# Attention 0 in fp32 lanes of 32 partitions, without the split of q and k and without the trip through DRAM

### What is the reference?

```python
def attn0(x, wq, bq, wk, bk, wv, bv, wo, bo):        # x: (4, 256, 256), normalized
    Q = (x @ wq + bq).reshape(b, s, 32, 8).transpose(0, 2, 1, 3)
    K = (x @ wk + bk).reshape(b, s, 8, 8).transpose(0, 2, 1, 3)
    V = (x @ wv + bv).reshape(b, s, 8, 8).transpose(0, 2, 1, 3)
    K_rep, V_rep = jnp.repeat(K, 4, axis=1), jnp.repeat(V, 4, axis=1)
    scores = jnp.einsum('bhqd,bhkd->bhqk', Q, K_rep) / sqrt(8)
    context = jnp.einsum('bhqk,bhkd->bhqd', softmax(scores), V_rep)
    return context.transpose(0, 2, 1, 3).reshape(b, s, 256) @ wo + bo

xn = layernorm(x)
x = x + attn0(xn) * silu(ffn0(xn))    # ffn0: dense up and down, product-key top-8 of 2048 experts, 8 heads
xn = layernorm(x)
x = x + attn1(xn) * silu(ffn1(xn))    # attn1: 16 causal heads with ALiBi; ffn1: int8 with a scale per token
```

### What was edited?

- q stays fp32 in a tile `ql`: group u of keys has the 32 partitions of lane u % 4 in half u // 4, of which each head uses 8. The four heads of a group come to partition 0 of the lane through three DMAs inside SBUF, each shifting all of `ql` by 8, 16 or 24 partitions.
- k is fp32 in a tile `kl` of the same lanes, padded with zeros through its weights, and a bias of one makes its ninth row. The split, the two DRAM tensors, the stacks, their clearing and the load of ones are gone.
- max0 and sc0 are fp32 products of 8 and 9 rows, issued in pairs for two lanes. The heads come in another order: first head 0 of each group, then head 1, and so on. Scores of a pair of heads need the maxima of 16 heads.
- The maxima of 8 heads are transposed in fp32, copied by ACT and written by DMA from SyncE's queue into the ninth row of each lane.
- v is projected apart from q and k. The order in which pv0 fills its banks is other, and so is the order of rows of wo.
- All lists of steps are new, with new banks. SyncE's list has the shifts and the maxima's DMAs among the weight loads.
- Tiles of layer 1 that lay over q, k and their parts get memory of their own.

The diff, cut:

```diff
 PE_PLAN = """
-    warm:0/0 norm0:0/0 qkv0:0/12 fold:0/34 up:0/5 up:1/0 up:2/1 up:3/2 down:0/3 downon:0 sim:0/45 sim:1/01 table:0/2 table:1/3
-    table:2/4 table:3/5 table:4/0 table:5/1 table:6/2 table:7/3 max0:0/4 max0:1/5 max0:2/4 max0:3/5 max0:4/4 max0:5/5 max0:6/4
 ...
+    warm:0/0 norm0:0/1 q0:0/2 up:0/3 k0:0/4 fold:0/50 max0:0/13 max0:1/24 max0:2/50 up:1/1 max0:3/32 up:2/4 nm0:0/5 max0:4/01
+    max0:5/32 max0:6/50 max0:7/14 up:3/3 down:0/2 downon:0 sim:0/53 nm0:1/0 table:0/1 sim:1/24 v0:0/5 max0:8/32 table:1/4 sc0:0/01
+    sc0:1/40 table:2/1 pv0:0 sc0:2/40 table:3/5 max0:9/34 pv0:1 pv0:2 max0:10/10 table:4/2 sc0:3/34 sc0:4/53 max0:11/45 max0:12/31
+    sc0:5/20 pv0:3 turnw:0/4 pv0:4 sc0:6/52 max0:13/31 max0:14/05 max0:15/43 table:5/1 nm0:2/0 pv0:5 sc0:7/50 turnh:0/2 turnh:1/4
 ...
     thirds:7
 """
 SP_PLAN = """
-    x:0 group:0 group:1 group:2 group:3 group:4 group:5 group:6 group:7 group:8 ones:0 store0:0 stack0:0 out:0
+    group:0 x:0 group:1 group:2 group:3 group:4 ql:1 ql:2 group:5 ql:3 group:6 lift0:0 lift0:1 group:7 group:8 lift0:2 lift0:3
+    out:0
 """
 
 
-PER_CALL = {"fold": 2, "sim": 2, "qkv0": 2, "max1": 2, "sc1": 2}
-STEPS = ("norm0", "up", "down", "fold", "sim", "turnw", "turnh", "table", "pick", "spread", "mix", "qkv0", "sc0", "sc1", "max0", "nm0",
+PER_CALL = {"fold": 2, "sim": 2, "max0": 2, "sc0": 2, "max1": 2, "sc1": 2}
+STEPS = ("norm0", "up", "down", "fold", "sim", "turnw", "turnh", "table", "pick", "spread", "mix", "q0", "k0", "v0", "sc0", "sc1", "max0", "nm0",
          "ctx0", "flip0", "proj0", "norm1", "kv1", "query1", "turnq", "quant", "max1", "nm1", "ctx1", "flip1", "proj1")
 
 
-def pair_of(n):
-
-    return n // 4, n % 4 // 2, n % 2
+def head0(m):
+
+    return m // KV0, m % KV0 // LANES, m % LANES
+
+
+def unit0(m):
+
+    return m // 16, 2 * (m % 16 // 8) + m % 4 // 2, m % 8 // 4, m % 2
 ...
-        qk = sb("qk", [P, DC + 1, S])
-        rest = sb("rest", [P, DC + 1, S])
-        parts = sb("parts", [P, PARTS, DC + 1, S], BF16)
-        stackq = sb("stackq", [P, H0, S], BF16)
-        stackk = sb("stackk", [P, KV0, S], BF16)
-        stackk_tail, stackq_tail = (k[CLEARED_FROM:P, :, :].rearrange("p h t -> p (h t)").bitcast(F32) for k in (stackk, stackq))
+        ql = sb("ql", [P, REP, HALVES, S])
+        kl = sb("kl", [P, HALVES, S])
         v0 = sb("v0", [P, TT, (KV0 + 1) * WIN])
         v0at = v0[:, :, 0:KV0 * WIN].rearrange("p t (g r) -> p t g r", r=WIN)[:, :, :, LEAD:LEAD + HD0]
         v0one = v0[:, :, 0:KV0 * WIN].rearrange("p t (g r) -> p t g r", r=WIN)[:, :, :, LEAD + HD0:LEAD + HD0 + 1]
-        nmax = sb("nmax", [P, TT, H0])
-        nrest = sb("nrest", [P, TT, H0])
-        nparts = sb("nparts", [P, MAX_GROUPS, TT, PARTS, GROUP_HEADS], BF16)
-        nmaxT = sb("nmaxT", [PARTS * GROUP_HEADS, MAX_GROUPS, S], BF16)
+        nmax = sb("nmax", [P, TT, REP, HALVES, LANES])
+        nmaxT = sb("nmaxT", [LANES, REP, HALVES, S])
 ...
-            def load_ones(_):
-
-                sp.wait_ge(stacks_cleared, CLEARINGS)
-                sp.dma_start(stackk[MAX_AT:P, :, :], given["ones"]).then_inc(ones_in, 16)
-
-            def store0(_):
-
-                sp.wait_ge(split_ready, 1)
-                sp.dma_start(scratchq.rearrange("a p c t -> p a c t"), parts[:, :, 0:DC, :]).then_inc(stored, 16)
-                sp.dma_start(scratchk.rearrange("a p t -> p a t"), parts[0:VD, :, DC, :]).then_inc(stored, 16)
-
-            def stack0(_):
-
-                sp.wait_ge(stored, STORED)
-                sp.wait_ge(stacks_cleared, CLEARINGS)
-                src = scratchq.rearrange("a (d h) c t -> (a d) (h c t)", d=HD0)
-                dst = stackq[0:STACKED, :, :].rearrange("r h t -> r (h t)")
-                sp.dma_start(dst, src.unsqueeze(1).broadcast_to([PARTS * HD0, PARTS, src.shape[1]])).then_inc(stack_in, 16)
-                for a in range(PARTS):
-                    src = scratchk.rearrange("c (d g) t -> d c (g t)", d=HD0)
-                    sp.dma_start(stackk[block_of(a), :, :].rearrange("r g t -> r (g t)"), src).then_inc(stack_in, 16)
+            def spread_q(r):
+
+                if r == 1:
+                    sp.wait_ge(drained["q0"], 1)
+                sp.dma_start(ql[0:P - HD0 * r, r, :, :], ql[HD0 * r:P, 0, :, :]).then_inc(ql_in[r], 16)
+
+            def lift0(r):
+
+                sp.wait_ge(drained["nm0"], r + 1)
+                for k in range(1, REP) if r == 0 else (r,):
+                    sp.wait_ge(ql_in[k], 16)
+                sp.dma_start(ql[MAX_AT:P:LANE, r, :, :], nmaxT[:, r, :, :]).then_inc(nmax_in[r], 16)
 ...
-            def qkv0(_):
+            def project0(stage, weights):
                 pe.wait_ge(arrived["att"], GROUP_IN["att"])
                 pe.wait_ge(drained["norm0"], 1)
-                ps = bank("qkv0", 0)
-                for a in range(DC):
+                ps = bank(stage, 0)
+                for a in range(HALVES):
                     for c in range(DC):
-                        ins = mm(ps[:, a * S:(a + 1) * S], wq0[:, c, a * P:(a + 1) * P], xnT[:, c, :],
+                        ins = mm(ps[:, a * S:(a + 1) * S], weights[:, c, a * P:(a + 1) * P], xnT[:, c, :],
                                  start=(c == 0), stop=(c == DC - 1))
-                ins.then_inc(filled["qkv0"], 1)
-                ps = bank("qkv0", 1)
-                for c in range(DC):
-                    mm(ps[:, 0:S], wk0[:, c, :], xnT[:, c, :], start=(c == 0), stop=(c == DC - 1))
-                mm(ps[:, S:S + TT * VD].rearrange("p (t d) -> p t d", d=VD), ident, bv0.unsqueeze(1).broadcast_to([P, TT, VD]),
+                ins.then_inc(filled[stage], 1)
+
+            def q0(_):
+                project0("q0", wq0)
+
+            def k0(_):
+                project0("k0", wk0)
+
+            def v0s(_):
+                pe.wait_ge(arrived["att"], GROUP_IN["att"])
+                pe.wait_ge(drained["norm0"], 1)
+                ps = bank("v0", 0)
+                mm(ps[:, 0:TT * VD].rearrange("p (t d) -> p t d", d=VD), ident, bv0.unsqueeze(1).broadcast_to([P, TT, VD]),
                    start=True, stop=False)
                 for t in range(TT):
                     for c in range(DC):
-                        ins = mm(ps[:, S + t * VD:S + (t + 1) * VD], xnT[:, c, tile(t)], wv0[:, c, :],
+                        ins = mm(ps[:, t * VD:(t + 1) * VD], xnT[:, c, tile(t)], wv0[:, c, :],
                                  start=False, stop=(c == DC - 1 and t == TT - 1))
-                ins.then_inc(filled["qkv0"], 1)
-
-            def max0(m):
-
-                if m == 0:
-                    pe.wait_ge(stack_in, STACK_IN)
-                ps, r = bank("max0", m), slice(0, MAX_AT)
+                ins.then_inc(filled["v0"], 1)
+
+            def max0(n):
+
+                two = [2 * n, 2 * n + 1]
+                r = head0(two[0])[0]
+                if n == 0:
+                    pe.wait_ge(drained["q0"], 1)
+                    pe.wait_ge(drained["k0"], 1)
+                if r > 0 and two[0] % KV0 == 0:
+                    pe.wait_ge(ql_in[r], 16)
+                to = [bank("max0", m) for m in two]
                 for t in range(TT):
-                    ins = mm(ps[:, t * S:(t + 1) * S], stackq[r, m, tile(t)], stackk[r, m // QUAD, :], start=True, stop=True)
-                ins.then_inc(filled["max0"], 1)
-
-            def nm0(g):
-
-                pe.wait_ge(copied, 2)
-                pe.wait_ge(nparts_ready, g + 1)
-                ps = bank("nm0", g)[:, 0:P].bitcast(BF16)
-                for t in range(TT):
-                    ins = tr(ps[0:PARTS * GROUP_HEADS, tile(t)], nparts[:, g, t, :, :].rearrange("p a h -> p (a h)"), identb[:, :])
+                    for ps, m in zip(to, two):
+                        _, a, ln = head0(m)
+                        rows = slice(LANE * ln, LANE * ln + HD0)
+                        ins = mm(ps[:, t * S:(t + 1) * S], ql[rows, r, a, tile(t)], kl[rows, a, :], start=True, stop=True)
+                        if t == TT - 1:
+                            ins.then_inc(filled["max0"], 1)
+
+            def nm0(r):
+
+                pe.wait_ge(drained["max0"], KV0 * (r + 1))
+                ps = bank("nm0", r)
+                for a in range(HALVES):
+                    for t in range(TT):
+                        ins = tr(ps[0:LANES, a * S + t * P:a * S + (t + 1) * P], nmax[:, t, r, a, :], ident)
                 ins.then_inc(filled["nm0"], 1)
 
-            def sc0(m):
-
-                if m == 0:
-                    pe.wait_ge(ones_in, 16)
-                u, kc, pair = pair_of(m)
-                hd = QUAD * u + 2 * pair
-                if hd % GROUP_HEADS == 0 and kc == 0:
-                    pe.wait_ge(nmax_in[hd // GROUP_HEADS], 16)
-                mm(bank("sc0", m)[:, :], stackk[:, u, tile(kc)], stackq[:, hd:hd + 2, :], start=True, stop=True).then_inc(filled["sc0"], 1)
+            def sc0(n):
+
+                two = [2 * n, 2 * n + 1]
+                pair, up, kc, _ = unit0(two[0])
```

(137 more changed lines are left out.)

78 lines of the change are left out of this document (19 added, 59 removed).

### What does the profiler show before the change?

One profiled execution on the slowest core, in us unless ns is written; L12 is line 12 of the kernel. 1 busy time (PEld: TensorE's weight loads), 2 busy tenths in 40 slices (PEclk: granted clock), 3 DMA queues, 4 the chain that ended last, 5 costly groups with the idle time before them and its releaser, 6 DMA issues.

```text
span 173.1 us, 4073 instructions; the slowest of 8 cores (166.3 to 173.1 us)
## 1 busy us (share of the span) xinstructions
PE 142.2 (82%) x1631; PEld 100.9 (58%) x1631; DVE 112.4 (65%) x372; ACT 81.7 (47%) x165; POOL 24.5 (14%) x26
## 2 busy tenths in 40 slices
PE   7487999993298689585979878999899999889752
PEld 5386887793033343132259527989789989572230
DVE  6605033497199899999764998992785843966031
ACT  4141286567710755465599662758004312315620
POOL 6210000079960650000000000000000000000000
PEclk9997599999755579966599999999879999999995
DMA  5889999267100000000000000000000000000000
GB/s 101 238 287 348 339 313 332 80 155 154 35 4 0 3 0 2 3 4 6 0 0 4 4 0 4 4 0 6 6 4 0 4 0 0 4 0 0 0 4 30
DMA packets 2920, 10.71 MB, mean 62 GB/s; under 512 B 291, under 2 KB 1859, under 8 KB 2318
## 3 DMA queue, kind: packets, MB, share of 16 engines
q1 hardware_dynamic: 2794, 10.41, 20.3%
q10 hardware_dynamic: 108, 0.05, 0.1%
HBM read 9.78 MB, written 0.62 MB: 60 GB/s over the span
## 4 chain that ended last, share of the span: by engine, by line
PE 50%; DMA 20%; DVE 15%; ACT 7%; issue 4%; SPq 1%; ACTq 1%; DVEq 0%
DMA scratchk<-parts 10%; PE turn L648 9%; DMA stackk<-scratchk 6%; PE turn L698 5%; PE turn L678 4%; PE turn L632 4%; PE turn L622 4%; PE outs L712 4%; ACT probs L990 3%; PE turn L607 3%; DMA stackq<-nmaxT 3%; DVE nmax L1240 2%; PE turn L803 2%; PE turn L829 2%; DMA x<-x 2%
## 5 line engine op out<-in xcount | busy, mean ns | idle before, releaser
L990 ACT ACTIVATE probs<-turn 128x512 f32<-128x512 f32 x40 | 21.5, 598 | 15.3 <-PE turn L698 9.1
L1240 DVE TENSOR_REDUCE nmax<-turn 128x2 f32<-128x512 f32 x32 | 19.9, 683 | 5.6 <-PE turn L678 5.3
L678 PE MATMUL turn<-stackk,stackq 125*128 125x256 bf16 x64 | 15.1, 387 | 8.8 <-DMA stackk<-scratchk 5.7
L942 ACT ACTIVATE hotT<-turn 128x1024 bf16<-128x1024 bf16 x16 | 15.2, 1035 | 3.0 <-PE turn L607 3.0
L678 PEld LDWEIGHTS turn<-stackk,stackq 125*128 125x128 bf16 x64 | 6.7, 126 | 16.8 <-DMA stackk<-scratchk 5.9
L648 PE MATMUL turn<-up_table,dots 128*128 128x256 f32 x64 | 15.8, 403 | 0.0
L698 PE MATMUL turn<-stackq,stackk 128*128 128x512 bf16 x32 | 11.6, 474 | 4.0 <-DMA stackq<-nmaxT 3.1
L492 POOL TENSOR_TENSOR left<-left,dots 128x512 f32<-128x512 f32 x8 | 10.0, 1274 | 33.7 <-ACT dots L925 33.7
L648 PEld LDWEIGHTS turn<-up_table,dots 128*128 128x128 f32 x64 | 12.9, 206 | 1.8
L712 PE MATMUL outs<-probs,v 128*32 128x256 f32 x128 | 11.2, 454 | 2.1 <-ACT probs L990 2.0
L622 PE MATMUL turn<-dots,hotT 128*128 128x32 bf16 x384 | 10.4, 177 | 2.0 <-issue 0.9
(11 more groups left out here) (202 smaller groups left out, 263.0 us busy)
## 6 DMA issues: line engine op xcount, KB each, us to landing
up_table<-w_up_table SPq DMA_DIRECT2D x1, 2048.0 KB, 24.4
late<-w_late SPq DMA_DIRECT2D x1, 1728.0 KB, 17.3
stackq<-scratchq SPq DMA_DIRECT2D x1, 1152.0 KB
wup<-w_wup SPq DMA_DIRECT2D x1, 1024.0 KB, 9.8
down_table<-w_down_table SPq DMA_DIRECT2D x1, 1024.0 KB, 13.9
hotT<-w_wqf SPq DMA_DIRECT2D x1, 512.0 KB, 10.0
wdown<-w_wdown SPq DMA_DIRECT2D x1, 512.0 KB, 12.5
att<-w_att SPq DMA_DIRECT2D x1, 448.0 KB, 6.6
```

What stands on the lines that cost most here:

```text
L678: ins = mm(ps[:, t * S:(t + 1) * S], stackq[r, m, tile(t)], stackk[r, m // QUAD, :], start=True, stop=True)
L942: fn(hotT[:, of % CHUNKS, at, :].rearrange("p k m -> p (k m)"), bank("turnh", n)[:, :].bitcast(BF16), ACT.Copy).then_inc(drained["turnh"], 1)
L990: fn(probs[:, at % PROBS, :], ps[:, :], ACT.Exp).then_inc(drained[stage], 1)
L1240: v.tensor_reduce(nmax[:, :, m], ps[:, :].rearrange("p (t k) -> p t k", k=S), AX.X, ALU.max, negate=True)\
```

### How long did it take before?

| what | value |
|---|---|
| median of 3 runs | 171.37 us (171.08 to 179.68) |
| profiled execution, span of its slowest core | 173.1 us |
| spans of the 8 cores | 166.3 to 173.1 us |
| busy in that span: PE, DVE, ACT, POOL | 142.2, 112.4, 81.7, 24.5 us |

### What happened to the run time?

Run time went up by 20.1%.

The changed kernel takes 206.27 us (204.81 to 209.09, 5 runs), the kernel before 171.45 us on the same chip. The ratio is 1.201, with a 95% interval of 1.190 to 1.213. The forecast was 158 us. Some executions of each kernel show one die longer than the other at a lower clock and take longer; the ratios leave them out, but the profiled execution after (die medians 199.3 and 194.7 us) is one of them, and so are all three of the bf16 kernel that issues each product four times and four of the five of the last experiment.

What follows compares the result with a forecast made beforehand. PE was taken to bound: its 72 us from 16 to 105 us, plus 14 for fp32, minus 11 for clock, end near 89 instead of 105; less 3 us for waits, 171.4 - 13 = 158 us, range 151 to 166.

Steps and rivals of the forecast that it cites:

- the trips through DRAM held attention 0 back: Before attention 0: store 16.77 us and stack 10.13 us go away; maxima begin near 14 us instead of 46.87.
- the clock would be full again between 46 and 90 us: PE in the middle: 10.82 us of work becomes 5.4 at full speed, 60 to 90 us gives back about 5 more.
- the one way to a slower time that the forecast named: PE's clock stays near 0.5 over narrow fp32 products, 28 us become over 50, time near 178 us; slower 0.05.
- PE would gain 14 us of work: Attention 0's fp32 products: 14 us for maxima, 9 to 15 for scores, against about 7 us each before.
- DVE's 22 us of maxima would lie in its idle time early: 32 maxima of about 0.7 us each fall where DVE worked 3.17 of 14 us, so DVE no longer bounds.
- the stretch behind the crowded middle keeps its length: The tail behind 105 us, nearly all PE, was claimed to last as long as before.
- The 3 us that the forecast took off for new waits: Allowance for new waits between PE, DVE and ACT, reducing the forecast gain from 16 to 13 us.

Runs made afterwards that it cites:

- the last experiment: Against the kernel of 32 rows in fp32, two picks moved before the mix's second half, tanh before the gate, residual after scaling: 183.19 to 192.58 us, median 191.78.

### Why was the prediction wrong?

The forecast was 158 us, 13 less than before; measured were 206.3 us, 35 more. The main cause: the products of 8 and 9 rows, where all of the array's 128 could take part, bring TensorE's clock down to half while TensorE is busy, and with 32 rows in place of 8 and 9, and nothing else changed but a clearing of unwritten rows of q, 20 of the 35 us come back (186.2 us).

**That the trips through DRAM held attention 0 back: right.** They are gone, and the first maximum is reduced at 19.6 us instead of 46.9, though not near 14 us as forecast.

**That the clock would be full again between 46 and 90 us: wrong, and this is the main cause.** The forecast subtracted 11 us for it and gave no reason why it should be. With the products of 8 and 9 rows that the change brings it is 0.50 (1.2 GHz) on the slowest core although PE is busy: 12.10 of 12.10 us from 19.7 to 31.8 us, and 27.7 of 30 us from 60 to 90. The later stretch is slow on all eight cores (0.50 to 0.63 at 27.5 us busy or more), the first one less so (15 to 45 us: 0.66 to 0.94, and 0.87 to 0.94 on the die that had the higher clock). Everything beside these products runs at half speed: eight records of the FFN's up product took 3.8 us there, and 2.0 once the rows were added. With nothing changed but the rows, 32 in each product (the added ones of k zero but for its row of ones), the kernel took 186.2 us instead of 206.3, and the clock was 0.90 to 0.94 instead of 0.80 to 0.83. So 20 of the 35 us are this. It is a matter of degree: with 32 rows one core still had 0.55 from 45 to 60 us with PE busy throughout, with 128 rows all eight had 1.00 there. It isn't fp32 as such: products of 8 and 9 rows that read only the upper bf16 halves of q and k, each issued four times over, took 201.6 us at clocks of 0.80 to 0.89. With all 128 rows it took 202.9 us at a clock of 0.94 to 0.97, although the products were then busy for 61.0 instead of 45.9 us.

A clock that stays near 0.5 over the narrow products was the one way to a slower time that the forecast named, with 178 us; slower had a chance of 5%. It was priced too low: only the narrow products were taken to double (28 to 50 us), and not the up product, the tables and the rest beside them.

The Trainium skill (TensorE: Matmul & The Clock Gate, Part 1) says that the clock is set by how busy the engine has lately been. The trace before fits that (0.50 from 46 to 60 us, with 3.2 us of idle time between products of 125 rows), but here an engine that the profile calls busy throughout got the lower level, and the number of rows alone lifted it. The measurement decides: busy time in the profile doesn't tell which level is granted.

**That PE would gain 14 us of work, 28 us of fp32 products for 14 before: too small.** In the kernel with 32 rows these products are busy for 37.9 us; by 1.13 us a call at full clock, 32 calls give 36 us, an estimate. The forecast took 0.21 us per 256-column product from a place in layer 1 where two calls stand next to each other, and 0.28 to 0.47 us for 512 columns. In the kernel with 32 rows a call that stands alone has only two lanes at work and takes 1.13 us for four products of 256 columns, 0.28 us each (the trace of before has single calls in layer 1 too, 8 products of 128 columns in 1.16 us); two calls in a row fill four lanes and take 1.16 us for eight. Two of 512 columns take 1.13 us alone, 0.56 us each. The list of steps puts other work between most calls. With 32 rows, reading only the upper bf16 halves, one pass instead of four, took these products from 37.9 to 13.4 us and the kernel from 186.2 to 178.7 us. That products on different lanes overlap is what the Trainium skill states (TensorE: Matmul & The Clock Gate, Part 3), and the traces agree: the same four products take 1.13 us on two lanes and 1.88 us when each uses all 128 rows, and eight on four lanes take 1.16 us.

**That DVE's 22 us of maxima would lie in its idle time early: mostly wrong.** Only 16 of 32 are done by 45 us, as the list puts the others behind the up and down products, the similarities and the tables. DVE was busy for 13.2 of 30 us from 15 to 45 us, and for 13.5 before: PE at half speed had given it no more. (Over the eight cores it was 13.2 to 19.3 us, before 13.5 to 14.8.) Even in the kernel that reads only the upper bf16 halves, with 8 and 9 rows, it was 17.4 us on the slowest core, a gain of 4 where 22 were reckoned with. The last maximum came at 91.6 us instead of 72.7.

**That the stretch behind the crowded middle keeps its length: wrong by 4 to 6 us.** From the first scaled factors to the end the slowest core took 72.2 us instead of 68.3, and the eight cores 72.2 to 74.2 instead of 65.4 to 68.3. PE's work didn't grow there (57.6 us busy, 59.2 before), its idle time did, from 9.1 to 14.6 us. 5.1 us of it are one wait for the second tile's factors, for which PE didn't wait before, as DVE's list has the first tile's residual ahead of the second tile's picks. The 3 us that the forecast took off for new waits are less than this stretch alone lost.

The sum of what the runs show: 20 us from the clock under narrow rows, 7.5 from the length of the fp32 products once the rows are added (8.6 by the ratios to the kernel before, as that kernel ran on another chip), and 6 that remain with bf16 halves and 32 rows (178.7 us against 172.8 of the kernel before on the same chip). The first two terms depend on their order: with 8 and 9 rows kept, the bf16 halves alone gave back 26.6 us, as short products go with a higher clock (0.86 to 0.89). The remaining 6 lie behind the first scaled factors, for these start at 98.6 to 104.6 us in the kernel with bf16 halves and 32 rows, and at 100.0 to 104.8 in the kernel before. What in the new orders makes them up isn't settled: with that residual and the mix taken later, PE's waits for the factors of both tiles fell from 6.7 to 2.7 us, but the stretch stayed as long, 72.3 to 73.7 us on the eight cores against 72.1 to 74.3.

### What carries over to other kernels?

A small product that leaves most rows of the array unused can cost more than its own time: look at the granted clock of busy stretches on every core, and try to fill the rows up to the lane's 32, with zeros in one of the two operands, which here gave back 20 us without a longer product. When a change trades one wide cheap product for narrow ones side by side, price them from a place where the calls stand as apart as they will, not from adjacent ones. Work that becomes ready earlier is done earlier only if the list of the engine that feeds it has room there: sum the feeding engine's work ahead of it first.

### What did the runs show of the hardware?

- On the slowest core PE busy for 12.10 of 12.10 us, with products of 8 rows between such of 128, was granted 0.50; the same list with 32 rows in place of 8 was granted 1.00 there. It isn't the same on each core: over all eight, 15 to 45 us had 0.66 to 0.94 with 8 rows and 0.97 to 1.00 with 32; 60 to 90 us had 0.50 to 0.63 and 0.77 to 0.89. 32 rows aren't always enough: core 7 had 0.55 from 45 to 60 us with PE busy for 15.00 of 15, where with 128 rows every core had 1.00.
- Operand type is not what counts: bf16 products of 8 and 9 rows, each issued four times, gave 201.6 us and clocks of 0.80 to 0.89, near the fp32 kernel's 206.3 us.
- Zeros in one operand are enough: in the kernel of 128 rows k is zero outside one lane of 32 (q isn't), and the clock was 1.00 from 60 to 90 us on all eight cores.
- With one pass per product, going from 8 and 9 to 32 rows made 1 to 2.4 us of difference (179.7 and 178.7 us, ratios 1.052 and 1.038).
